# Attention outputs kept transposed, a last stage with stationary weights, and value products in halves

**Trace summary.** The page is one execution under the profiler, slowest core; times in us unless marked ns, Lnnn a source line. Parts: engine busy times, 40 slices in busy tenths (PEclk is TensorE's granted clock), DMA queues, the critical chain, the costliest instruction groups (busy, mean ns, idle before and its releaser), DMA issues. The chain is left out here.

```text
span 1377.7 us, 27467 instructions
## 1 busy us (share of the span) xinstructions
PE 1261.0 (92%) x6716; PEld 646.5 (47%) x6718; DVE 1034.6 (75%) x1653; ACT 751.6 (55%) x1616; POOL 538.6 (39%) x829
## 2 busy tenths in 40 slices
PE   5986848978999999999999999999899999989998
PEld 2543423323333333333333333333588888856665
DVE  6567778866788888888888888888455555538777
ACT  4534421755677777777777777777433333322221
POOL 6865744456522223231313222230276776740000
PEclk9998965998999999999999999999999999989999
DMA  5355414444433133322332133312455555547773
GB/s 188 122 145 180 141 45 143 176 120 159 123 81 77 52 96 88 77 60 76 97 78 71 55 97 85 81 49 68 142 158 160 156 157 160 160 165 225 239 236 124
DMA packets 126756, 169.27 MB, mean 123 GB/s; under 512 B 50109, under 2 KB 98653, under 8 KB 124702
## 3 DMA queue, kind: packets, MB, share of 16 engines
q1 hardware_dynamic: 111358, 126.79, 32.2%
q0 software_dynamic: 15360, 42.04, 9.4%
HBM read 96.58 MB, written 71.64 MB: 122 GB/s over the span
## 5 line engine op out<-in xcount | busy, mean ns | idle before, releaser
L982 DVE TENSOR_REDUCE mx<-pm 128x1 f32<-128x1024 f32 x532 | 626.7, 1220 | 87.6 <-PE pm L1051 87.5
L957 ACT ACTIVATE pr<-pst 128x512 f32<-128x512 f32 x1024 | 530.1, 602 | 215.3 <-PE pst L1075 214.4
L1075 PE MATMUL pst<-qt,kt 50*128 50x512 f32 x1024 | 403.1, 469 | 2.6 <-ACT pr L957 1.7
L1051 PE MATMUL pm<-kt,qt 48*128 48x512 f32 x1064 | 361.7, 451 | 19.7 <-DVE mx L982 15.1
L1051 PEld LDWEIGHTS pm<-kt,qt 48*128 48x128 f32 x1064 | 168.1, 193 | 269.7 <-DVE mx L982 238.9
L1085 PE MATMUL po<-pr,vt 128*17 128x512 f32 x2048 | 274.5, 608 | 0.7 <-ACT pr L957 0.7
L1075 PEld LDWEIGHTS pst<-qt,kt 50*128 50x128 f32 x1024 | 174.3, 187 | 86.9 <-ACT pr L957 79.2
L875 POOL CAST mp<-mx 128x16 fp32r<-128x16 f32 x33 | 6.5, 198 | 421.5 <-DVE mx L982 421.5
L1220 POOL DMA_INDIRECT s_y<-ys_c,slot_c x144 | 140.1, 973 | 78.7 <-issue 55.2
L1283 PE MATMUL c_pG<-w13s,xt_c 128*128 x576 | 150.1, 384 | 0.1
L897 POOL DMA_INDIRECT s_xg<-p_rows,p_slot x128 | 124.9, 976 | 56.5 <-issue 29.9
(11 more groups left out here) (197 smaller groups left out, 1337.0 us busy)
## 6 DMA issues: line engine op xcount, KB each, us to landing
xg<-s_xg SPq DMA_DIRECT2D x144, 128.5 KB
yg<-s_y SPq DMA_DIRECT2D x32, 512.0 KB, 4.3
kt<-s_k SPq DMA_DIRECT2D x34, 256.0 KB
qt<-s_q SPq DMA_DIRECT2D x68, 128.0 KB
s_q<-stg SPq DMA_DIRECT2D x32, 256.0 KB
s_k<-stg SPq DMA_DIRECT2D x32, 256.0 KB
vt<-s_v SPq DMA_DIRECT2D x17, 272.0 KB, 11.5
w13s<-w SPq DMA_DIRECT2D x1, 4608.0 KB, 15.1
```

The source lines that it names most:

```text
L957: nc.scalar.activation(pr[:, (k % 2) * 4 + ORDER[i], :], pst[bank(gg, k, i)][:, :], ACT.Exp, scale=SCALE).then_inc(exp_ok, 1)
L982: nc.vector.tensor_reduce(mx[:, half, col:col + 1], pm[slot][:, :, :].rearrange("p a n -> p (a n)"), AX.X, ALU.max).then_inc(mx_free, 1)
L1051: mm = pe.matmul(pm[slot][:, kk, :], qt[buf][rows, half, pair, qi * P:(qi + 1) * P], kt[buf][rows, pair, kk * 512:(kk + 1) * 512], start=T ...
L1075: pe.matmul(pst[bank(buf, k, i)][:, :], kt[buf][rows, pair, kc * P:(kc + 1) * P], qt[buf][rows, half, pair, :], start=True, stop=True)\
```

**Timings so far.**

| what | value |
|---|---|
| median of 3 runs | 1379.11 us (1377.12 to 1379.61) |
| the profiled execution: its own time, its span | 1379.73 us, 1377.7 us |
| mean granted TensorE clock, share of full speed | 0.955 |
| busy shares PE, DVE, ACT, POOL | 92%, 75%, 55%, 39% |
| DMA | 169.27 MB, 123 GB/s |
| score maxima on VectorE (L982) | 532 times, 1220 ns each |
| stage d on VectorE for each token tile | L1401 416 ns, L1405 4 times 484 ns, L1381 425 ns, L1386 415 ns, L1392 423 ns |
| stage b, first quad to last | about 230 to 973 us |
| stage d on TensorE | 1228.8 us to the end |

**Task.**

```python
xn = layernorm(x)                                       # 4096 tokens x 256
q, k, v = split(xn @ W_qkv + b_qkv); q, k = rope(q), rope(k)
o = softmax(q @ k.T / 4) @ v                            # per batch and head, 1024 x 1024
attn = o.reshape(B, T, C) @ W_out + b_out
w, idx = top4(sigmoid(xn @ w_gate.T))                   # grouped, weights sum to 1
routed = sum_e w_e * ((silu(xn @ w1_e.T) * (xn @ w3_e.T)) @ w2_e.T)
shared = (silu(xn @ w1_s.T) * (xn @ w3_s.T)) @ w2_s.T
out = x + attn + routed + shared
```

**Change tried.** Seven things change together.

- Stage b no longer turns or normalises its outputs. `po` (17 rows for each head, the last one the softmax sum) is copied to `osb` and stored transposed, as `s_o[head, 17, token]`. The "out" uses of `pm` are gone.
- The product with V is made in two halves of 256 queries, one after each of the quad's two maximum tasks. The fourth score product is made in its own quad instead of the next. `ORDER` becomes `[2, 3, 0, 1]`.
- `AHEAD` is 22 instead of 20, and TensorE's loop over the groups is unrolled.
- Stage a also stores the normalised rows transposed (`s_xt`).
- While stage c runs, the sums are read, inverted once, sent through memory so that they are repeated over 16 rows of a head, and multiplied into the transposed outputs `ot` in 16 pieces of 128x512; `ot` and the transposed normalised rows `xT` are loaded to stay.
- Stage d's shared expert has the weights stationary and 512 tokens moving, so it makes its hidden rows transposed, and no tile is turned.
- Stage d and the SyncE and VectorE streams of stage c are unrolled.

```diff
+def straight(total, per, work):
+    deepest = max(lag for lag, _ in work)
+    for n in range(total + deepest):
+        for lag, part in work:
+            k = n - lag
+            if 0 <= k < total:
+                part(k, k % per, k // per)
...
+            def store_xt(k, t, b):
+                sp.wait_ge(xt_ok, k + 1)
+                sp.dma_start(s_xt.rearrange("(c p) n -> p c n", p=P)[:, :, k * P:(k + 1) * P], xt[:, t % 4, :, :])\
+                    .then_inc(xt_out[t % 4], 16)
...
-AHEAD = 20
+AHEAD = 22
...
-ORDER = [2, 0, 1, 3]
+ORDER = [2, 3, 0, 1]
...
-            more = {2: ["out"], 10: ["out"], ROWS1: ["rows"], ROWS0: ["rows"]}.get(k, [])
+            more = {ROWS1: ["rows"], ROWS0: ["rows"]}.get(k, [])
...
-                sp.wait_ge(mx_free, use + 1)
-                dst = s_o[bass.ds((j // 2) * T + half * QH, QH), bass.ds((j % 2) * 2 * GR + gg * GR, GR)]
-                sp.dma_start(dst.rearrange("(n p) c -> p n c", p=P),
-                             on[:, half, :, :, :].rearrange("p n h d -> p n (h d)")).then_inc(o_out[half], 16)
+                sp.wait_ge(osb_ok, u + 1)
+                dst = s_o[bass.ds((j % 2) * 2 * HG + gg * HG, HG), :, bass.ds((j // 2) * T + half * QH, QH)]
+                for h in range(HG):
+                    sp.dma_start(dst[h:h + 1].rearrange("a w t -> (a w) t"), osb[32 * h:32 * h + VW, half, :])\
+                        .then_inc(o_out[half], 16)
...
-            def normalise(use, slot, half, u, outs):
...
-            def turn_out(slot, use, u):
...
-            def pv(buf, k, q, u):
+            def pv(buf, k, q, u, part):
 
-                pe.wait_ge(exp_ok, 4 * (q + 1))
-                if k % 8 == 0:
+                cols = slice(part * QH // 2, (part + 1) * QH // 2)
+                if part == 0:
+                    pe.wait_ge(exp_ok, 4 * (q + 1))
+                if k % 8 == 0 and part == 0:
                     need(pe, osb_ok, u)
                 for h in range(HG):
-                    mm = pe.matmul(po[32 * h:32 * h + VW, :], vt[buf][:, k % 8, h * VW:(h + 1) * VW],
-                                   pr[:, (k % 2) * 4 + h, :], start=(k % 8 == 0), stop=(k % 8 == 7),
+                    mm = pe.matmul(po[32 * h:32 * h + VW, cols], vt[buf][:, k % 8, h * VW:(h + 1) * VW],
+                                   pr[:, (k % 2) * 4 + h, cols], start=(k % 8 == 0 and part == 0), stop=(k % 8 == 7 and part == 1),
                                    tile_position=(0, 32 * h))
...
                         for m in range(2):
                             for kk in range(2):
                                 max_half(mbuf, us[m], slots[m], place(g, k, m), kk)
-                                if m + kk:
-                                    if k % 8 == 0 and m + kk == 1:
-                                        pe.wait_ge(mrow_in[k // 8], 32 * (g + 1))
-                                    scores(gg, k, 2 * m + kk - 1, q)
-                                elif not (isinstance(q, int) and q == 0):
-                                    scores(gg if k else 1 - gg, (k - 1) % QUADS, 3, q - 1)
...
-                            pv(pb, pk, q - 1, 2 * g + pk // 8 if k else 2 * g - 1)
+                                if k % 8 == 0 and m + kk == 0:
+                                    pe.wait_ge(mrow_in[k // 8], 32 * (g + 1))
+                                scores(gg, k, 2 * m + kk, q)
+                            if k == 1 and m == 0:
+                                pe.wait_ge(v_in[gg], 16 * (j + 1))
+                            if not (isinstance(q, int) and q == 0):
+                                pb, pk = (gg, k - 1) if k else (1 - gg, QUADS - 1)
+                                pv(pb, pk, q - 1, 2 * g + pk // 8 if k else 2 * g - 1, m)
...
-            rounds(pe, NG // 2, body)
+            for j in range(NG // 2):
+                body(j)
...
+            sp.dma_start(sums[:], s_o[:, D, :].rearrange("h (b t) -> h b t", t=QH)).then_inc(sums_in, 16)
+            def load_rows(n):
+                c, b = n // B, n % B
+                sp.dma_start(ot[:, c, b * T:(b + 1) * T],
+                             s_o[c * H // 2:(c + 1) * H // 2, 0:D, b * T:(b + 1) * T]).then_inc(ot_in, 16)
...
+                rows = s_rec[c * H // 2:(c + 1) * H // 2, m * QH:(m + 1) * QH].unsqueeze(1)
+                sp.dma_start(rb[:, n % 2, :], rows.to_broadcast([H // 2, D, QH])).then_inc(rb_in[n % 2], 16)
...
+                    nc.vector.reciprocal(recs[:], sums[:]).then_inc(recs_ok, 1)
...
+                nc.vector.tensor_tensor(ot[:, c, cols], ot[:, c, cols], rb[:, n % 2, :], ALU.mult).then_inc(on_ok, 1)
...
+            def up(k, t, g):
+                if t % 2:
+                    return
+                u, b = k // 2, k // TPB
+                if k % TPB == 0:
+                    pe.wait_ge(keep["xT_in"], 16 * B)
+                need(pe, h_ok, u - 1)
+                for gu, done in enumerate((gate_ok, up_ok)):
                     for c in range(CC):
+                        mm = pe.matmul(pG[u % 2 * 2 + gu][:, :], w13[:, c, E + u % 2, gu * F:(gu + 1) * F],
+                                       xT[b][:, c, g % 2 * QH:(g % 2 + 1) * QH], start=(c == 0), stop=(c == CC - 1))
+                    mm.then_inc(done, 1)
+
+            def down(k, t, g):
+                pe.wait_ge(h_ok, 2 * g + 2)
+                need(pe, ys_ok, k - 3)
                 for c in range(CC):
+                    pe.matmul(pA[k % 4][:, 0:C], ot[:, c, k * P:(k + 1) * P], wo[:, c, :], start=(c == 0), stop=False)
                 for n in range(NS):
+                    mm = pe.matmul(pA[k % 4][:, 0:C], hT[:, g % 2, n, t * P:(t + 1) * P], w2[:, E + n, :],
+                                   start=False, stop=(n == NS - 1))
                 mm.then_inc(pa_ok, 1)
+            straight(NT, PER, [(0, up), (DOWN, down)])
```

More of the change, by code:

```diff
@@ L117, in steps, with stage_a @@
     round_(n, deepest)
-def stage_a(nc, x, w_qkvg, b_qkv, rope, s_q, s_k, s_v, s_xn, keep, first):
+def straight(total, per, work):
[5 more added lines that the diff above has]
+                part(k, k % per, k // per)
+def stage_a(nc, x, w_qkvg, b_qkv, rope, s_q, s_k, s_v, s_xn, s_xt, keep, first):
     W = 3 * C + E
@@ L176, in stage_a @@
         st_out, v_out, xn_out = first["st_out"], first["v_out"], first["xn_out"]
+        xt_out = first["xt_out"]
         lg_ok, ex_ok, ex_used = sem("lg_ok"), sem("ex_ok"), sem("ex_used")
@@ L732, in stage_b @@
         mrow = sb("mrow", [16 * PARTS, 2, P], F32R)
-        osb = sb("osb", [P, QH])
-        rec = sb("rec", [P, 16])
-        on, o_out = keep["on"], keep["o_out"]
+        osb, o_out = keep["osb"], keep["o_out"]
         ident = keep["ident"]
@@ L816, in _ @@
                 sp.wait_ge(first["xn_out"][i], 16 * NT // 4)
+                sp.wait_ge(first["xt_out"][i], 16 * NT // 4)
             def body(j):
@@ L832, in body @@
                         weights(g)
-                    store(place(g, 10, 2), 0, j, gg)
+                    store(2 * g, 0, j, gg)
                     rows(place(g, ROWS0, 2), 0, 1 - gg)
@@ L857, in _ @@
                 load_slots(sp, s_xg, keep, k, k)
-            store(FIRST + NG * PER, 1, NG // 2 - 1, 1)
+            store(2 * NG - 1, 1, NG // 2 - 1, 1)
             sp.wait_ge(mrow_in[0], 32 * (NG + 1))
@@ L1021, in body @@
                             slot = (FIRST + before[k] + i) % 2
[L1022 to L1030, removed]
+                            if what == "rows":
                                 half = 1 if k == ROWS1 else 0
@@ L1150 @@
+            for part in range(2):
+                pv(1, QUADS - 1, NG * QUADS - 1, 2 * NG - 1, part)
+BUF_X, BUF_Y = 8, 4
 FIRST_XG = 8
@@ L1155, in load_slots, with load_token_tile, stage_c @@
     eng.dma_start(keep["xg"][:, t, :], s_xg[bass.ds(k * P, P), :]).then_inc(keep["g_in"][t], 16)
[L1158 to L1167, removed]
+def load_token_tile(eng, x, keep, k):
+    eng.dma_start(keep["xr"][:, k % BUF_X, :], x.rearrange("b t c -> (b t) c")[k * P:(k + 1) * P, :])\
+        .then_inc(keep["x_in"][k % BUF_X], 16)
+def stage_c(nc, x, s_xt, s_o, s_rec, s_xg, s_y, keep):
     PER, HALF = 8, 4
@@ L1178, in stage_c @@
         ht = sb("ht_c", [P, 2, P])
+        sums = sb("sums", [P, QH])
+        recs = sb("recs", [P, QH])
+        rb = sb("rb", [P, 2, QH])
+        sums_in, recs_ok, recs_out = sem("sums_in"), sem("recs_ok"), sem("recs_out")
+        rb_in, on_ok, ot_in = [sem(f"rb_in{i}") for i in range(2)], sem("on_ok"), sem("ot_in")
+        ot, xT = keep["ot"], keep["xT"]
         ident = keep["ident"]
@@ L1189, in stage_c @@
         UP, HT, DOWN = 1, 3, 4
+        NORM, PIECES = 36, 16
         @block.sync
@@ L1193, in _, with load_recs @@
             for i in range(2):
-                sp.wait_ge(o_out[i], 16 * NG)
-            for k in range(EARLY):
-                load_token_tile(sp, x, s_xn, s_o, keep, k, k)
-            def load(k, t, j):
-                if isinstance(k, int) and k < FIRST_XG:
```

(170 more changed lines are left out.)

132 lines of the change are left out of this document (29 added, 103 removed).

**Effect.** Run time went up by 7.5%.

The changed kernel takes 1482.47 us (median of 10 runs) against 1378.77 us: ratio 1.0746, 95% interval 1.0718 to 1.0773. It is slower, and far outside the range forecast.

The account below looks back on a forecast made before the run. Stage b was taken as TensorE's quad work close to VectorE's 2.36 us, stage d as bound by TensorE. From 1379 us, minus 55 (stage b) and 34 (stage d), plus 5 (stages a and c), came 1295 us, range 1265 to 1328.

Parts of the forecast that it names:

- The two 'out' uses: Stage b: the dropped "out" uses of `pm` save about 1.6 us a group, 22 us over 13 groups.
- Stage b: 55 us: Whole stage b gets 55 us shorter: 27 us from quads, 22 us from "out" uses, perhaps 6 us from first groups.
- the added traffic of stage c: Stage c: about 14 MB more traffic, priced with one reciprocal and sixteen multiplies at 3 us together.
- The quad: Stage b: a quad likely takes 2.47 us instead of 2.60, 0.13 us less.
- the 27 us expected of the halves: Stage b: halves refill each maximum task sooner; 0.13 us less a quad over about 208 quads after 400 us.
- Stage d: Bound by TensorE; without turns a tile takes 3.45 us instead of 4.11, 34 us less in all.
- a short tail: End of stage d: an unsized remainder added to about 110 us for 32 tiles, against 149 us before.
- Stage c: One reciprocal, sixteen multiplies and about 14 MB more traffic beside a TensorE without idle time cost 3 us.
- The way to the other side: Stage b: if V's 1.05 us is fixed, quads grow to about 3.4 us, ending near 1480 us; slower had chance 0.05.

**Why the prediction was wrong.**

**The main cause.** The changed kernel stores each head's attention output as 17 rows of 2 KB, sixteen values and the softmax sum. Such a store runs at the pace of one DMA engine: where four of them run alone, the DMA share is 0.05 to 0.07 (one engine of sixteen would be 0.0625) and the rate mostly 27 GB/s or less, and they take 7 us, where the one store of before, with nearly the same bytes, landed in 2.0 us. The small transfer that brings the score maxima into `qt` is issued behind them and is there about 9 us after its issue (627.3 to 636.7 us in one group). TensorE waits for it 63.2 us in all, in 13 of the 16 groups (us in total, times, longest), and works at half clock afterwards:

```profile
PE pst L1067 <- DMA qt<-mrow: 63.2, 13, 5.3
```

With 16 rows in each store and the sums in one more, the kernel took 1331.3 us instead of 1482.5, 151 us less. Four stores of 17 rows, added to the kernel before behind each of its own stores, made it take 1481.7 us, and the same additions with 16 rows 1380.0 us.

The Trainium skill, page "DMA: Bandwidth & Descriptors", section "Why a DMA increments its semaphore by 16 and not by 1", states how this comes about: for a transfer of this kind the number of engines is the largest number up to 16 that divides the slowest dimension of both sides, and the lowest-numbered engines are taken. By it 17 rows get one engine and 16 rows sixteen, and the maxima's rows, 16 on one side and 2 on the other, get two, the slow one among them. The trace agrees with the first (a share near 1/16) and with the queueing; which engines were taken, no run here shows.

**The step that failed.** "The two 'out' uses are most of it, say 1.6 us ... Stage b: 55 us": the prediction priced what left stage b, the turns of the outputs and some waiting in each quad, and gave the new path of the outputs, the transposed store, no price at all there. It weighed the added traffic of stage c by its bytes, 14 MB, and by bytes alone there is hardly more to store in stage b than before (four times 34 KB for 128 KB). But it was the shape of the transfers that counted, and what is queued behind them.

**What the loss is made of.** In the group at 609 us of the changed kernel TensorE stands for 5.3 us and then works for about 10.7 us at half clock, where a quad takes 4.26 us instead of 2.44: 10.7 / 4.26 x 1.82, another 4.6 us. The sum, 9.9 us, agrees with the difference between the 51.9 us of this group and the 42.1 us of one with stores of 16 rows. Over eleven groups the means are 52.7 and 42.0 us, so 13 groups give about 139 of the 144 us by which stage b is longer than with stores of 16 rows.

**The other terms, by the kernel with stores of 16 rows.**

- The quad was forecast at 2.47 us and is 2.44. But the 27 us expected of the halves are 12.2 us, measured by making the product whole again (1343.5 against 1331.3 us). A group is only 1.1 us shorter in halves and not 16 times 0.17; turning the score maxima, waiting for the copy of `po` and waiting for the next group's queries cost TensorE about 1.4 us a group more there than with the whole product. All of stage b gave 37.6 us, where 55 were forecast. (Of these, 22 us stood for 1.6 us in each of 13 groups, which is 20.8.)
- Stage d was forecast at 3.45 us a tile, 34 us less. A pair of tiles takes 6.88 us, 3.44 each, and 30.6 us came in the changed kernel, 30.0 with stores of 16 rows. This step held. The miss of 3 to 4 us is in what the estimate had as "a short tail", some 5 us beside 32 tiles. The tail behind TensorE's last product is as long as that, 5.5 us. Not in the sum is the start: the granted clock is 0.50 in the first 4 us of the stage, so the first twelve products of 512 columns run for 12.8 us where 10.3 would do at the later pace (four of them in 3.43 us). Timeline of TensorE in the changed kernel, its products of the shared expert (`d_pG`) and the first output projection (`d_pA`):

```profile
1355.98 12.93 PE L1426 MATMUL d_pG<-kt,w13s 128*128 128x512 f32 x24 [5.39 <-PEq L1148]
1368.74 1.03 PE L1434 MATMUL d_pA<-wos,ot 128*128 128x256 f32 x4
...
1372.20 3.60 PE L1426 MATMUL d_pG<-kt,w13s 128*128 128x512 f32 x8
...
1379.08 3.60 PE L1426 MATMUL d_pG<-kt,w13s 128*128 128x512 f32 x8
...
1467.77 1.03 PE L1436 MATMUL d_pA<-w2s,hT_d 128*128 128x256 f32 x4
```

- Stage c was forecast to lose 3 us and loses 20.1 in the changed kernel, 15.5 with stores of 16 rows. Leaving the normalisation out took 9.6 of the 15.5 away. The largest single wait in it is that for the reciprocal: VectorE is held for 3.35 us, and TensorE, which needs VectorE's copy of the hidden rows, stands 3.20 us and comes back at half clock. With stores of 16 rows the same wait is 2.67 us and the clock stays at 1.00, so there the price is the wait alone (timeline of the changed kernel, then the row with stores of 16 rows, then a stretch of 5 us of the changed kernel: span, busy PE, PEld, DVE, ACT, POOL, clock, DMA share, GB/s).

```profile
1095.10 3.35 DVE L1269 RECIPROCAL recs<-sums 128x512 f32<-128x512 f32 x1 [0.44 <-DMA sums<-s_o]
...
1099.07 1.22 PE L1318 MATMUL c_pY<-w2s,ht_c 128*128 x2 [3.20 <-DVE ht_c L1258]
```

```profile
955.83 0.69 PE L1319 MATMUL c_pY<-w2s,ht_c 128*128 x2 [2.67 <-DVE ht_c L1259]
```

```profile
1100.00:1105.00 5.00, 5.00 (x15) 3.83 (x14) 1.54 (x5) 0.66 (x2) 2.13 (x5) 0.52 0.71 195
```

With stores of 16 rows these misses, 17.4 us in stage b, 12.5 in stage c and 4.0 in stage d, account for 34 of the 36 us between the 1331 us measured and the 1295 forecast.

**The way to the other side.** The prediction named one way to a slower kernel: "the V product's 1.05 us is a fixed price of its loads", so that two halves would cost 2.1 us, with about 1480 us in all. The time came out there by coincidence, but not by that way: at full clock half a product blocks TensorE for 0.55 us, and the 1.05 us that half a product shows in places is the half clock after the wait.

**What to carry to other kernels.**

Price a new transfer by how many engines it can be split over, not by its bytes alone: here a first dimension of 17 instead of 16 made four small stores take 7 us at the pace of one engine. Then ask what is issued behind it on the same queue and how soon somebody needs that; moving the urgent transfer ahead of the slow one also removed the wait here (1347.5 us in one run). Issuing it from another queue was not tried. And take slack out of a pipeline with the interruptions in the sum: a quad 0.17 us shorter gave 12 us over 256 quads and not 43.

**What the runs showed of the hardware that was not expected.**

- A wait of about 5 us costs more than its length, because the clock is at 0.50 when TensorE resumes. In the changed kernel this is another 4.6 us. In the kernel before with added stores of 17 rows it is less: a group takes 51.2 us there and 44.6 us with added stores of 16 rows, 6.5 us for a wait of about 5. How long the clock stays at half differed. In the changed kernel, with the product with V in halves, it was back at 1.00 about 11 us after the first product; in the kernel before with added stores of 17 rows, with the product whole, about 4 us after. In both, TensorE is busy throughout the stretches of 2 us between. The reason was not tested.
- The Trainium skill, page "TensorE: Matmul & The Clock Gate", Part 1, says that the throttled state is the default and activity releases it. The traces agree: with the waits the granted clock was 0.87 on average over 500 to 1000 us, and with the wait gone it was 1.00 over 500 to 900 us, while TensorE's busy share rose from 87% to 95%.
- SyncE is held for 6 to 10 us at the first store after the K, Q and V loads (6.38 us before, 8.72 in one group of the changed kernel and 10.00 in another, 7.26 with stores of 16 rows). Before and with stores of 16 rows, no wait for the maxima came of it between 500 and 900 us.
